# Fewer filler matmuls ahead of three attention stages, and a projection moved ahead of a feed-forward chunk in a six-layer stage

**Profile.** One profiled execution on the slowest core, in us unless ns is written; L12 is line 12 of the kernel. 1 busy time (PEld: TensorE's weight loads), 2 busy tenths in 40 slices (PEclk: granted clock), 3 DMA queues, 4 the chain that ended last, 5 costly groups with the idle time before them and its releaser, 6 DMA issues. The chain is left out here.

```text
span 2330.4 us, 60712 instructions
## 1 busy us (share of the span) xinstructions
PE 2126.2 (91%) x25190; PEld 1284.3 (55%) x25234; DVE 1329.2 (57%) x3365; ACT 1129.5 (48%) x2592; POOL 970.7 (42%) x865
## 2 busy tenths in 40 slices
PE   6998999999987999999999999999889889999884
PEld 3445666655553555555556555555545567455453
DVE  3535454447835776777777767777437523476322
ACT  1333545215533676767676776767515301255221
POOL 2001000020126887878787878888210123200213
PEclk8999999999998999999999999999879989999897
DMA  2110000000002021111121211111000033100411
GB/s 69 25 37 1 1 1 1 1 15 7 3 1 75 19 62 28 48 41 44 41 48 33 64 28 48 42 43 28 18 10 11 1 98 108 25 5 2 140 37 41
DMA packets 70579, 78.56 MB, mean 34 GB/s; under 512 B 10624, under 2 KB 48649, under 8 KB 70306
## 3 DMA queue, kind: packets, MB, share of 16 engines
q1 hardware_dynamic: 63490, 61.22, 10.2%
q0 software_dynamic: 3696, 10.56, 1.6%
q10 hardware_dynamic: 3120, 2.89, 0.6%
HBM read 40.90 MB, written 6.82 MB: 20 GB/s over the span
## 5 line engine op out<-in xcount | busy, mean ns | idle before, releaser
L3640 POOL TENSOR_TENSOR l1fb_rinv<-l1fb_ssq,neghalf 128x8 f32<-128x8 f32 x192 | 315.9, 1646 | 150.6 <-DVE l1fb_ssq L3683 148.0
L3783 ACT ACTIVATE l1fb_p<-ps,l1fb_shift 128x64 f32<-128x64 f32 x768 | 177.7, 315 | 148.1 <-PE ps L3940 127.2
L3642 POOL TENSOR_TENSOR l1fb_qk<-l1fb_qk,l1fb_r 128x512 f32<-128x512 f32 x192 | 244.3, 1273 | 0.0
L3847 PE MATMUL ps<-l1fb_wqkv,l1fb_xs 128*128 128x512 f32 x384 | 218.8, 652 | 6.4 <-DVE l1fb_r L3693 6.3
L3644 POOL TENSOR_TENSOR l1fb_qk<-l1fb_qk,l1fb_rinv 128x512 f32<-128x512 f32 x192 | 200.1, 1042 | 15.1
L635 PE MATMUL ps<-ident_b 128*128 128x512 bf16 x700 | 166.6, 388 | 6.5 <-PEq L723 1.7
L3693 DVE TENSOR_TENSOR l1fb_r<-ps,l1fb_turn_tab 128x256 f32<-128x256 f32 x384 | 142.8, 413 | 0.0
L3690 DVE TENSOR_TENSOR l1fb_qk<-ps,l1fb_turn_tab 128x512 f32<-128x512 f32 x192 | 132.3, 689 | 13.9 <-POOL l1fb_qk L3642 12.0
L3681 DVE TENSOR_REDUCE l1fb_ssq<-l1fb_sq 128x8 f32<-128x512 f32 x192 | 129.7, 675 | 2.9 <-ACT l1fb_sq L3763 2.9
L3763 ACT ACTIVATE l1fb_sq<-ps 128x512 f32<-128x512 f32 x192 | 118.6, 618 | 11.5 <-PE ps L3847 10.8
L3878 PE MATMUL ps<-ident,l1fb_qk 128*128 128x128 f32 x768 | 117.4, 276 | 4.9 <-ACT l1fb_v L3775 2.4
(11 more groups left out here) (726 smaller groups left out, 4791.8 us busy)
## 6 DMA issues: line engine op xcount, KB each, us to landing
l1fb_v<-l1fb_v SPq DMA_DIRECT2D x48, 260.0 KB, 4.4
l1fb_v<-l1fb_v SPq DMA_DIRECT2D x48, 195.0 KB, 3.9
l1fb_wqkv<-in_L_ffn_Wqkv SPq DMA_DIRECT2D x24, 256.0 KB, 2.8
l3f_w<-in_L_ffn_W SPq DMA_DIRECT2D x21, 256.0 KB, 6.6
l1fb_wqkv<-in_L_ffn_Wqkv SPq DMA_DIRECT2D x6, 512.0 KB, 5.6
l1fb_wo<-in_L_ffn_Wo SPq DMA_DIRECT2D x6, 512.0 KB, 4.1
l1fb_w<-in_L_ffn_W SPq DMA_DIRECT2D x6, 341.0 KB, 3.0
l3f_xs<-zeros SPq DMA_DIRECT2D x1, 1344.0 KB, 7.0
```

What stands on the lines that cost most here:

```text
L3640: nc.gpsimd.tensor_tensor(w.rinv[:, u, :], w.ssq[:, u, :], chip.neghalf[:, 0:8], ALU.pow).then_inc(*w.unit_norm.end(f"rinv{u}"))
L3642: nc.gpsimd.tensor_tensor(w.qk[:, u, :], w.qk[:, u, :], fp(w.r2), ALU.add).then_inc(*w.unit_norm.end(f"add{u}"))
L3783: last = nc.scalar.activation(w.p[:, c % 2, q, j, :], ps[:, SCORE_BANK + j, q * SEEN:(q + 1) * SEEN], ACT.Exp, bias=w.shift[:, c, j, q:q + 1])
L3847: nc.tensor.matmul(ps[:, PROJ_BANK(u), :], w.xs[:, x.odd, q * P:(q + 1) * P], w.wqkv[:, col:col + 512], start=True, stop=True)\
```

**Old kernel.**

- time, median of 3 runs: 2328.25 us (2326.71 to 2332.23)
- profiled execution: its time, its span: 2332.23 us, 2330.4 us
- TensorE matmul busy: 2126.2 us, 91%
- TensorE weight load busy: 1284.3 us, 55%
- VectorE busy: 1329.2 us, 57%
- ScalarE busy: 1129.5 us, 48%
- GpSimd busy: 970.7 us, 42%
- mean granted TensorE clock: 0.963

**Reference program.**

```python
def local_attention(q, k, v):            # windows of 32, each sees itself and the one before
    sim = jnp.einsum('bhwie,bhwje->bhwij', bq, bk2) * QK_SCALE
    sim = jnp.where(mask, -jnp.finfo(sim.dtype).max, sim)
    attn = jax.nn.softmax(sim, -1)
    out = jnp.einsum('bhwij,bhwje->bhwie', attn, bv2)
...
def attn_layer(x, Wqkv, qs, ksc, Wo):    # 16 heads of 64, normed and rotated q and k
...
def ffn_layer(x, g, bln, W1, b1, W2, b2):
    xn = (x - mu) / jnp.sqrt(var + 1e-05) * g + bln
    hg = xn @ W1 + b1
    a, gate = jnp.split(hg, 2, -1)
    return a * jax.nn.gelu(gate, approximate=False) @ W2 + b2
...
for i in range(DEPTH):                   # DEPTH = 6
    x = attn_layer(shift_tokens(x), Wqkv[i], q_scale[i], k_scale[i], Wo[i]) + x
    x = ffn_layer(shift_tokens(x), ln_g[i], ln_b[i], W1[i], b1[i], W2[i], b2[i]) + x
```

**Modification.** Three calls of `stay_busy` ahead of the first scores issue fewer filler matmuls: 18 instead of 24 in `l0_attn`, 24 instead of 34 in `l3_xattn`, 31 instead of 50 in `l1_attn`. In the plan of TensorE for the six-layer stage `p8` and `value2'` change places. The plans of the other engines and all waits stay.

```diff
@@ l0_attn
             turn_tokens(nc, chip, 4, 1).then_inc(*pe.end("xT1"))
-            stay_busy(nc, chip, 5, 24)
+            stay_busy(nc, chip, 5, 18)
             eng.wait_ge(*dve.done("v0"))
@@ l3_xattn
-            stay_busy(nc, chip, 1, 34)
+            stay_busy(nc, chip, 1, 24)
             eng.wait_ge(*act.done("q0"))
             eng.wait_ge(*dve.done("v1"))
@@ l1_attn
-            stay_busy(nc, chip, 7, 50)
+            stay_busy(nc, chip, 7, 31)
             eng.wait_ge(*dve.done("v0"))
@@ PE_PLAN
-... B3 S3 T2 t7' G1 V1 p3 value2' p8
+... B3 S3 T2 t7' G1 V1 p3 p8 value2'
              B4 S4 T3 G2 t0 V2 p4 y1    B5 S5 T4 G3 t1 V3 p5 y2' mean p9 ...
```

More of the change, by code:

```diff
@@ L3474 @@
 BEHIND = 2
-PE_PLAN = """B0 S0 T7' G6' t4' V6' p0 t5'    B1 S1 p1 spread' T0 gate' G7' V7'    B2 S2 p2 G0 V0 T1 t6' value0'    B3 S3 T2 t7' G1 V1 p3 value2' p8
+PE_PLAN = """B0 S0 T7' G6' t4' V6' p0 t5'    B1 S1 p1 spread' T0 gate' G7' V7'    B2 S2 p2 G0 V0 T1 t6' value0'    B3 S3 T2 t7' G1 V1 p3 p8 value2'
              B4 S4 T3 G2 t0 V2 p4 y1    B5 S5 T4 G3 t1 V3 p5 y2' mean p9    B6 S6 T5 G4 t2 V4 p6 var p10    B7 S7 T6 G5 t3 V5 p7 p11""".split()
```

**Predicted.** The prediction took TensorE to set the pace in the six-layer stage, the largest part. It summed 2328.25 + 11 (swap) - 1 (first attention's fillers) + 5 (clock) = 2343 us, 2333 to 2351 in 8 of 10 cases; slower 0.82.

**Effect.** The edit cost 0.52% of the run time.

The changed kernel takes 2342.92 us (median of 20 runs, 2333.45 to 2350.38) against 2329.19 us for the kernel before (20 runs, 2322.94 to 2343.4). The ratio is 1.0052 with a 95% interval of 1.004 to 1.0065: slower by 12 us, 9 to 15 (the two medians lie 13.7 us apart).

What follows compares the result with a forecast made beforehand.

Steps and rivals of the forecast that it cites:

- the forecast bound: Behind the waits of the two later attentions: a clock drop costs 1.7 to 4.7 us in each, together about +5 us.
- an earlier stretch: Elsewhere in the kernel before: 2.0 us of idle in 4 us, followed by granted clock 0.50 for some 9 us.
- its 11 us: Six-layer stage: the swapped order costs 0.5 us in each of about 22 units, +11 us.
- its -1 us: First attention: six fewer filler matmuls save at most 1.3 us, taken as -1 us.
- the clock's part: Two later attentions: longer idle time lowers the clock, together about +5 us.
- The strongest case against the forecast: Six-layer swap free, clock holds in both later attentions: 2327 us, at most 2324; faster 0.07, within 0.2% 0.11.

**Why the prediction was right, and the steps that missed.**

The change moved one projection of TensorE ahead of an independent feed-forward matmul in every unit of a six-layer stage, and cut three runs of filler matmuls that stand ahead of a DMA wait. The kernel went from 2329.19 to 2342.92 us, ratio 1.0052 (1.004 to 1.0065). **The main cause is the new order in the six-layer stage.** TensorE's matmuls ran in the order of the plan in every trace. The projection writes a PSUM bank that ScalarE has still to empty, and it started 0.15 us behind that copy. The feed-forward matmul used to run in that time. With the projection first, TensorE idles 0.41 us and does the matmul afterwards; a unit takes 39.75 instead of 39.27 us. The new order alone made the kernel 1.0042 times as long (1.0018 to 1.0066, +10 us); with the same new order and ScalarE's copy moved 0.5 us earlier the unit was back at 39.27 us and the time at 0.9992 of before (0.9972 to 1.0012).

- *The projection starts when the copy ends, whatever stands before it, so the order costs 0.5 us in each of 22 units, 11 us.* Right; the size was 0.47 to 0.49 us in 20 units, 9.65 us over the stage. With the copy earlier and the old order the projection still started 0.56 us behind the feed-forward matmul (0.57 us before), so in the kernel before that matmul filled the wait to within 0.03 us.
- *The same wait stands in 23 units, since the weight load of that line waited 20.6 us for the copy.* This reading was wrong, though the forecast did not suffer from it. The line serves four projections, and the waits are those of the last one, for another copy: they are 20.7 us in 23 units in the changed kernel too, and also with the copy moved earlier, where the projection in question no longer waits. That the gap recurs in each unit had been seen in one unit only and came true by luck; 21 new waits of 0.41 us in the changed kernel bear it out.
- *Nothing behind it gives the delay back.* Right. TensorE is 0.46 us late right behind the two exchanged steps and 0.48 us late at the end of the unit. The remaining waits of TensorE there, for ScalarE's gates (0.75 us before and after) and for its softmax weights (0.45 and 0.47 us), moved with it. VectorE's last gating step came to wait 0.28 us for the later feed-forward matmul, which by these numbers added 0.02 us at most.
- *Fewer fillers ahead of the two later attentions save nothing.* Right. The first scores wait for the key and query DMAs. The idle time ahead of them went from 0.85 to 4.99 us and from 1.05 to 3.19 us (5.0 and 3.2 were forecast).
- *The longer idle time lowers the clock, 1.7 to 4.7 us in each, +5 us together.* Right in kind and about right in size: 3.3 us and 1.6 us in the changed kernel, and +5 us (ratio 1.0001 to 1.004) with the shorter fillers alone. The granted clock was 1.00 behind both waits before, and 0.50, that is 1.2 instead of 2.4 GHz, for some 7 us and some 3.4 us after. The sum hides a scatter: in the run with the fillers alone the lower clock lasted about 16 us behind the wait of the cross attention and cost 7.5 us, more than the forecast bound. That bound went by an earlier stretch that was taken as 9 us at half clock; its windows add up to 10. The Trainium skill, page "TensorE: Matmul & The Clock Gate", section "HAM oscillation — how this bites in real kernels", prices a throttled stretch at its length times (1 - 1.2/2.4). The traces agree: 6.8 us at half clock against 3.3 us lost, 3.4 against 1.6, 16 against 7.5.
- *Six fewer fillers in the first attention give 1 us back.* This step failed. In the trace before, the mask matmul followed the last filler at once, and the forecast took that as a sign that the fillers were the bound. That execution had the clock at 0.50 nearly up to the fillers, which left the load 1.2 us more to land; that this hid the wait is argued, not tested. In the three executions with 24 fillers at full clock the load ends the wait (0.52 to 0.54 us of idle time), as it does with 18 (1.85 and 2.05 us); from the first filler to the mask matmul it is 5.87 to 5.88 us with 24, and 5.91 and 6.10 us with 18. There the trim gives 0. What it gives in an execution like that of before no trace shows.

The three parts, 9.65 + 3.3 + 1.6 = 14.6 us, lie within the interval of the measured ratio (9 to 15 us). That the forecast of 2343 us hit the median to 0.1 us is luck: it started from 2328.25 us where the 20 runs gave 2329.19, its 11 us were 9.65, its -1 us was 0, and the clock's part differs by 6 us between two traces of the same code in those stages. The strongest case against the forecast, that the copy would come earlier by itself or the shift would vanish in the gates' waits, did not occur: the copy starts 0.78 us behind the start of the query and key projection ahead of it in the old order and 0.77 us in the new one.

Open: why one execution keeps the lower clock for 3.4 us and another for 16 (it fell behind both waits in both traces with short fillers, and in none of the four with long ones), and whether the changed kernel is faster in the last stage, as its one trace is.

**What to carry to other kernels.**

Where an engine runs its steps in the order of the plan, put a step with no open dependency ahead of the step that waits; the reverse cost 0.48 us a unit here. A filled gap does not show among the waits: it is found in the timeline, where the step it waits for ends just before the waiting matmul starts. A table of waits by line can mix several steps of one helper, so look up in the timeline which of them waits. Before cutting filler matmuls ahead of a load, see what ends the wait: if it is the load, fewer fillers save nothing and can cost the clock. See it in more than one execution, as the clock ahead of the fillers can hide the wait. If a wait must be shortened, move its producer: two steps of ScalarE exchanged took away the whole 0.48 us.

**What the runs showed of the hardware.**

- A wait of 3.1 to 3.2 us of TensorE was followed by a granted clock of 0.50 for 3.4 us in one execution and for about 16 us in another, with the same code in that stage; waits of 5.0 us were followed by about 7 us in both. The Trainium skill, page "TensorE: Matmul & The Clock Gate", section "What's actually happening", says of the start of a kernel that the number of slow matmuls varies between runs; here the same is seen in the middle of one.
- Two idle times of equal length ended differently. In the kernel before, 2.02 us without a matmul (up to 1967.01) was followed by the clock at 0.50 for about 10 us; in the changed kernel 2.05 us ahead of the first attention's mask matmul left it at 1.00. Fillers of 3.19 and 4.05 us ran right ahead of them.
- Executions of identical code scatter from 2316.9 to 2340.5 us on one chip. One stretch of the last stage, which no change touched and where GpSimd issues indirect DMAs, took between 37.8 and 47.9 us in six traces. So a difference of two profiled executions (6.8 us here) is no measure of a change of 12 us; the comparison stage by stage is.
